# Self attention of a decoder layer: score matmuls on 64-row halves of the array, with four masked key copies per tile

## The chip, the cores and the metric

The kernel runs on one core of a Trainium2 chip. The metric is the time of one execution on the device in microseconds (us); lower is better. The engines are named as the profile names them: PE is TensorE (PEld its weight loads), DVE is VectorE, ACT is ScalarE, POOL is GpSimd, SP is SyncE, which here only issues DMAs. Each engine runs its own instructions in order, and they meet at semaphores.

## The reference

One decoder layer with a layernorm behind each part, on x of 64 sequences x 64 tokens x 256 channels, that is 4096 rows:

```python
x = layernorm(x + self_attention(x, w_q, w_k, w_v, w_o))     # 16 heads of 16 channels, causal, 8-bit rows, ternary weights
x = layernorm(x + cross_attention(x, ctx, ...))              # 8 heads of 8 channels
x = layernorm(x + feed_forward(x, w_gate, w_up, w_down))     # 2:4 sparse
```

The part that matters here is the scores of the self attention:

```python
q = bitlinear(x, w_q).reshape(B, S, H, D).transpose(0, 2, 1, 3)     # H = 16, D = 16, S = 64
attn = einsum('bhsd,bhtd->bhst', q, k) / sqrt(D)
attn = softmax(where(causal, attn, -1e30))
```

## The kernel before

The three parts run one after another, each over all rows. The self attention (`self_attention`) takes 32 tiles of 128 rows, so a tile holds two sequences (`b` = 0 and 1). It is a software pipeline written out by hand. In step j, PE makes the scores of tile j, turns the probabilities of tile j-1 and the outputs of tile j-2, and projects the queries and keys of tile j+2. The steps at the start and at the end are unrolled, and the 22 in the middle (6 to 27) stand in a hardware loop with two steps in its body. Every engine has a `body` in which the order of the work of one step is fixed:

- PE: `scores` (L396 to L404), `turn_o` (L435), `turn_prob` of the first half (L411), `turn_x` (L367, L368), `turn_prob` of the second half, `project_o` (L448), `project_qk` (L378), `weighted` (L423), `project_v` (L389).
- DVE: `softmax` (two row maxima L558, two subtractions L563), `magnitudes_x` (L580), `queries_keys` (L573, copies queries and keys of tile j+2 out of PSUM), `value_scales` (L602), `residual` (L642), `sums_inverse` and `outputs` (L586, L592), `variance_a` (L647), `magnitudes_o` (L597), `variance_b` (L652), then the scales (L610 to L625) and `quantise_o` (L629, L634).
- POOL: the inverse deviation of tile j-2 (L703, L705, L709), the rounded 8-bit rows of tile j+3 (L720, and L724, which writes `xi`), and then the masked key copies of tile j+2 (`kbd`, L733).
- ACT: copies out of PSUM (`xiT` L479, `oiT` L514, `probT` L508, `vz` L493), the exponentials (L501) and the normalised rows (L521).

The 16 heads come as two groups `g` of eight: the 128 channels of a group lie on 128 partitions, 16 per head. To get eight separate products from one contraction over 128 partitions, POOL writes eight copies of the keys, and in copy `hh` only the 16 rows of head `hh` are kept (`headmask[:, hh:hh + 1]` is 1 there and 0 elsewhere). PE first puts the causal mask into a PSUM bank with a matmul against the identity (L398), and then adds, for each of the two sequences, queries times masked keys (L401): 128 rows of contraction, 64 output rows, 512 columns (8 heads x 64 keys), in fp32. The two sequences use the two 64-column halves of the array and the two 64-partition halves of the bank `psS[g]`. The trace shows each fp32 matmul as two instructions. Bank `psS[0]` is announced to DVE (`s_S`) when group 0 is through, bank `psS[1]` when group 1 is.

The waits that the prediction speaks of are these: `scores` waits for `kbd` of its tile (`s_kbd`) and for the subtractions of the tile before (`s_sub`); `turn_x` waits for `xi` from POOL, and for ACT's copy `oiT`, since both use the PSUM tile `psX`; `project_v` waits for `residual` (`s_z`), since both use `psV`; L703 on POOL waits for L652 on DVE (`s_mv`).

Of the kernel before, what the change touches and what calls it, by code (L numbers as in the profile page):

```python
# [9 lines left out]
F32 = mybir.dt.float32  # L10
# [3 lines left out]
ALU = mybir.AluOpType  # L14
# [3 lines left out]
P = 128  # L18
T = 256
SEQ = 64  # L20
# [215 lines left out]
def self_attention(nc, W, x, w_dram, d, x1, late, ctx_in):  # L236

    NT = x.shape[0] // P
    with ExitStack() as ctx:
        wT, step127, headmask, causal1 = quantise_weights(nc, ctx, W, d, w_dram)  # L240

        def sb(name, shape, dt):
            return ctx.enter_context(nc.sbuf_tensor("a_" + name, shape, dt))

        def psum(name, shape, dt):
            return ctx.enter_context(nc.psum_tensor("a_" + name, shape, dt))

        def sem(name):
            return ctx.enter_context(nc.semaphore("a_" + name))
# [21 lines left out]
        xiT = sb("xiT", [P, 2, 2, P], F16)  # L271
        arow = sb("arow", [P, P], F32)
        qkT = sb("qkT", [P, 2, 2, 2, P], F32)
        kbd = sb("kbd", [P, 2, 2, 8, P], F32)
        vz = sb("vz", [P, 2, 2, 8, 34], F32)
        rowmax = sb("rowmax", [P, 2, 8], F32)
        prob = sb("prob", [P, 2, 2, 8, SEQ], F32)
        probT = sb("probT", [P, 2, 8, P], F32)
# [15 lines left out]
        psS = [psum(f"psS{g}", [P, 8, SEQ], F32) for g in range(2)]  # L294
        psP = [psum(f"psP{g}", [P, 4, P], F32) for g in range(2)]
        psO = psum("psO", [P, 512], F32)

        s_init, s_zero = sem("init"), sem("zero")
        s_past_sp, s_past_dve, s_past_pool = W["s_past"]
        s_xin, s_xres = pair("xin"), pair("xres")  # L300
        s_amax, s_mag, s_xscale, s_vscale, s_inv, s_rounded, s_xi = sem("amax"), sem("mag"), sem("xscale"), sem("vscale"), sem("inv"), sem("rounded"), sem("xi")
# [2 lines left out]
        s_S, s_max, s_sub, s_exp = sem("S"), sem("max"), sem("sub"), sem("exp")  # L304
# [7 lines left out]
        def run(eng, body):  # L312
            pipeline(eng, body, NT, ahead=3, behind=3)
# [40 lines left out]
        @block.tensor  # L354
        def _(pe):
            pe.wait_ge(s_init, 4)

            def turn_x(t):

                pe.wait_ge(s_xi, t.n + 1)  # L360

                if t.since(1):
                    pe.wait_ge(s_arow, t.n)
                if t.since(4):
                    pe.wait_ge(s_oiT, t.n - 3)
                for a in range(2):
                    pe.transpose(psX16[:, a * P:a * P + P], xi[:, t.k, a * P:a * P + P], W["ident16"][:, :])  # L367
                pe.matmul(psX[:, 256:256 + P], scales[:, 1 - t.k, MAG, 0:1].to_broadcast([P, P]), W["ident"][:, :], start=True,  # L368
                          stop=True).then_inc(s_x, 1)

            def project_qk(t):
                pe.wait_ge(s_xiT, t.n + 1)
                if t.since(1):
                    pe.wait_ge(s_qkT, t.n)
                for i in range(2):
                    for g in range(2):
                        for a in range(2):
                            mm = pe.matmul(psQK[:, i, g, :], wT[:, i, a, g * P:g * P + P], xiT[:, t.k, a, :],  # L378
                                           start=(a == 0), stop=(a == 1))
                mm.then_inc(s_qk, 1)  # L380

            def project_v(t):

                if t.since(1):
                    pe.wait_ge(s_vz, t.n)
                if t.since(3):
                    pe.wait_ge(s_z, t.n - 2)
                for a in range(2):
                    mm = pe.matmul(psV[:, 0, :], xiT[:, t.k, a, :], wT[:, 2, a, :], start=(a == 0), stop=(a == 1))  # L389
                mm.then_inc(s_v, 1)  # L390

            def scores(t):
                pe.wait_ge(s_kbd, t.n + 1)
                for g in range(2):
                    if t.since(1):
                        pe.wait_ge(s_sub, 2 * (t.n - 1) + g + 1)  # L396

                    pe.matmul(psS[g][:, :, :].rearrange("p h t -> p (h t)"), identb[:, :],  # L398
                              causal[:, :, :].rearrange("p h t -> p (h t)"), start=True, stop=False, skip_group_check=True)
                    for b in range(2):  # L400
                        mm = pe.matmul(psS[g][b * SEQ:(b + 1) * SEQ, :, :], qkT[:, t.k, 0, g, b * SEQ:(b + 1) * SEQ],  # L401
                                       kbd[:, t.k, g, :, b * SEQ:(b + 1) * SEQ], start=False, stop=True,
                                       skip_group_check=True)
                    mm.then_inc(s_S, 1)  # L404

            def turn_prob(t, i):
                pe.wait_ge(s_exp, 2 * t.n + i + 1)
                if t.since(1):
                    pe.wait_ge(s_PT, 2 * (t.n - 1) + i + 1)
                for pr in range(4):  # L410
                    mm = pe.transpose(psP[i][:, pr, :], prob[:, t.k, i, 2 * pr:2 * pr + 2, :].rearrange("p h t -> p (h t)"),  # L411
                                      W["ident"][:, :])
                mm.then_inc(s_P, 1)

            def weighted(t):
                pe.wait_ge(s_vz, t.n + 1)
                if t.since(1):
                    pe.wait_ge(s_o, t.n)
                for i in range(2):
                    pe.wait_ge(s_PT, 2 * t.n + i + 1)  # L420
                    for pr in range(4 * i, 4 * i + 4):
                        for b in range(2):
                            mm = pe.matmul(psO[b * SEQ:(b + 1) * SEQ, pr * 34:pr * 34 + 34],  # L423
                                           probT[:, t.k, pr, b * SEQ:(b + 1) * SEQ], vz[:, t.k, b, pr, :],
                                           start=True, stop=True, skip_group_check=True)
                mm.then_inc(s_O, 1)

            def turn_o(t):
                pe.wait_ge(s_oi, t.n + 1)

                pe.wait_ge(s_arow, t.n + 4 if t.at(3).there() else NT)
                if t.since(1):
                    pe.wait_ge(s_oiT, t.n)
                for a in range(2):
                    mm = pe.transpose(psX16[:, a * P:a * P + P], oi[:, a * P:a * P + P], W["ident16"][:, :])  # L435
                mm.then_inc(s_oT, 1)

            def project_o(t):
                pe.wait_ge(s_oiT, t.n + 1)

                if t.at(2).there():
                    pe.wait_ge(s_vz, t.n + 3)
                elif t.at(1).there():
                    pe.wait_ge(s_vz, t.n + 2)
                if t.since(1):
                    pe.wait_ge(s_z, t.n)
                for a in range(2):
                    mm = pe.matmul(psV[:, 1, :], oiT[:, a, :], wT[:, 3, a, :], start=(a == 0), stop=(a == 1))  # L448
                mm.then_inc(s_Y, 1)

            def body(it):
                if it.there():
                    scores(it)
                if it.at(-2).there():
                    turn_o(it.at(-2))
                if it.at(-1).there():
                    turn_prob(it.at(-1), 0)
                if it.at(2).there():
                    turn_x(it.at(2))
                if it.at(-1).there():  # L460
                    turn_prob(it.at(-1), 1)
                if it.at(-2).there():
                    project_o(it.at(-2))
                if it.at(2).there():
                    project_qk(it.at(2))
                if it.at(-1).there():
                    weighted(it.at(-1))
                if it.at(1).there():
                    project_v(it.at(1))

            run(pe, body)
# [220 lines left out]
        def _(pool):  # L692

            nc.gpsimd.memset(vz[:, :, :, :, :], 0.0).then_inc(s_zero, 1)

            def body(it):
                t = it.at(-2)
# [13 lines left out]
                t = it.at(3)  # L711
# [13 lines left out]
                t = it.at(2)  # L725
                if t.there():

                    pool.wait_ge(s_qkT, t.n + 1)
                    if t.since(2):
                        pool.wait_ge(s_S, 2 * (t.n - 1))  # L730
                    pool.sem_inc(s_past_pool, 1)
                    for hh in range(8):
                        ins = nc.gpsimd.tensor_scalar(kbd[:, t.k, :, hh, :], qkT[:, t.k, 1, :, :], headmask[:, hh:hh + 1],  # L733
                                                      1.0, ALU.mult, ALU.mult)
                    ins.then_inc(s_kbd, 1)

            run(pool, body)


# [1000 lines left out]
```

## Time and profile before

| | |
|---|---|
| time, median of 3 runs | 1194.51 us (1194.27 to 1194.96) |
| span of the profiled execution, first to last instruction | 1191.9 us |
| time of the profiled execution | not listed apart from its span |
| PE / DVE / ACT / POOL busy, share of the span | 89% / 78% / 54% / 56% |
| mean granted TensorE clock, share of 2.4 GHz | 0.976 |

The self attention fills the span from about 15 us to 270 us, and it is the only part that the change touches. A busy share is a mean over three parts with different limits, so what the change is worth is read from the self attention's own steps. A row of the timeline gives start and length in us, the engine, the line, the operation with its output and inputs, the count, and in brackets the idle time of that engine before it and what ended it.

### The profile page before, as it was taken

How to read it: one execution, taken by the hardware profiler on the slowest of the kernel's cores; microseconds unless marked ns; L12 is line 12 of the kernel's file. 1: busy time of each engine (PE TensorE's matmuls, PEld its weight loads, DVE VectorE, ACT ScalarE, POOL GpSimd, SP SyncE). 2: the span in 40 equal slices, each digit the busy share in tenths (PEclk: the TensorE clock that was granted, in tenths of full speed). 3: DMA queues.
4: the chain of work that ended last, by engine and by line, in shares of the span. 5: the costliest groups of instructions: out<-in, count | busy, mean ns of one | idle time of the engine just before them, and what ended most of it. 6: DMA issues, size and time to landing. Idle time of an engine off the chain costs nothing. (4 is left out here: it accounts for less than half of the span.)

```text
span 1191.9 us, 28654 instructions
## 1 busy us (share of the span) xinstructions
PE 1064.8 (89%) x8018; PEld 594.3 (50%) x8018; DVE 935.3 (78%) x2146; ACT 640.5 (54%) x1405; POOL 663.8 (56%) x1223
## 2 busy tenths in 40 slices
PE   2988888874998999999999999999979999999984
PEld 1455444443444545544544544544435566566653
DVE  4888888973777877878878878878848889889882
ACT  1677777751666766766767767766741122212211
POOL 2777777746665676676666666666201342432342
PEclk9999999986999999999999999999989999999998
DMA  2111111211223121111121121111130011011101
GB/s 71 40 58 53 53 53 53 62 55 38 82 74 93 52 55 49 51 56 48 52 56 47 52 56 48 51 53 43 33 98 18 18 36 54 18 54 54 36 18 35
DMA packets 78916, 60.27 MB, mean 51 GB/s; under 512 B 14736, under 2 KB 77584, under 8 KB 78864
## 3 DMA queue, kind: packets, MB, share of 16 engines
q1 hardware_dynamic: 78864, 59.63, 17.2%
q8 instruction: 27, 0.44, 0.2%
q14 instruction: 25, 0.20, 0.1%
HBM read 34.15 MB, written 12.58 MB: 39 GB/s over the span
## 5 line engine op out<-in xcount | busy, mean ns | idle before, releaser
L1155 DVE TENSOR_REDUCE b_rowmax<-b_psS 128x2 f32<-128x512 f32 x512 | 340.4, 685 | 117.1 <-PE b_psS L915 115.0
L1087 ACT ACTIVATE b_prob<-b_psT 128x512 f32<-128x512 f32 x512 | 298.6, 598 | 93.2 <-PE b_psT L947 91.2
L1286 POOL TENSOR_SCALAR b_qbd<-b_dense,w_headmask 96x256 f16<-96x256 f16 x512 | 239.8, 487 | 107.6 <-DMA b_dense<-b_parts 107.6
L915 PE MATMUL b_psS<-b_dense,b_qbd 96*128 96x256 f16 x1024 | 200.3, 277 | 12.4 <-POOL b_qbd L1286 10.7
L947 PE MATMUL b_psT<-b_qbd,b_dense 97*128 97x512 f16 x512 | 195.4, 382 | 1.1 <-DMA b_qbd<-b_shiftT 1.1
L1641 POOL TENSOR_TENSOR c_h<-c_h,c_key 128x512 f32<-128x512 f32 x64 | 79.2, 1270 | 201.2 <-DVE c_key L1590 201.2
L961 PE MATMUL b_psO<-b_prob,b_vaug 128*32 128x256 f32 x2048 | 163.6, 391 | 0.2 <-ACT b_prob L1087 0.2
L1515 ACT ACTIVATE c_th<-c_psG 128x512 f32<-128x512 f32 x64 | 38.2, 597 | 206.4 <-PE c_psG L1458 206.4
L915 PEld LDWEIGHTS b_psS<-b_dense,b_qbd 96*128 96x128 f16 x1024 | 79.5, 98 | 106.2 <-issue 65.2
L1469 PE MATMUL c_psD<-w_wd,c_h 128*128 128x256 f32 x512 | 116.5, 387 | 9.0 <-POOL c_h L1641 9.0
L733 POOL TENSOR_SCALAR a_kbd<-a_qkT,a_headmask 128x256 f32<-128x256 f32 x256 | 116.9, 478 | 0.0
L1469 PEld LDWEIGHTS c_psD<-w_wd,c_h 128*128 128x128 f32 x512 | 99.0, 195 | 24.2 <-POOL c_h L1641 9.8
L1458 PE MATMUL c_psG<-c_xT,c_gparts 128*128 128x512 f16 x384 | 94.6, 383 | 3.8 <-DVE c_xT L1549 3.8
L1458 PE MATMUL c_psU<-c_xT,c_uparts 128*128 128x512 f16 x384 | 94.3, 382 | 0.0
L961 PEld LDWEIGHTS b_psO<-b_prob,b_vaug 128*32 128x32 f32 x2048 | 40.3, 108 | 82.0 <-issue 59.3
L1292 POOL TENSOR_TENSOR b_ropes<-b_swapped,w_sin 128x512 f32<-128x512 f32 x32 | 40.6, 1269 | 58.3 <-ACT b_swapped L1109 58.3
L401 PE MATMUL a_psS<-a_kbd,a_qkT 128*64 128x512 f32 x256 | 70.1, 626 | 0.0
L1556 DVE SCALAR_TENSOR_TENSOR c_sg<-c_th,c_psG 128x512 f32<-128x512 f32 x64 | 43.6, 681 | 32.3 <-ACT c_th L1515 32.3
L1079 ACT ACTIVATE b_shiftT<-b_psN 8x128 f16<-8x128 f16 x128 | 34.0, 266 | 58.4 <-PE b_psN L931 57.3
L1458 PEld LDWEIGHTS c_psG<-c_xT,c_gparts 128*128 128x128 f16 x384 | 37.6, 98 | 48.8 <-DVE c_xT L1549 4.4
L1458 PEld LDWEIGHTS c_psU<-c_xT,c_uparts 128*128 128x128 f16 x384 | 37.9, 99 | 46.2 <-issue 1.7
L947 PEld LDWEIGHTS b_psT<-b_qbd,b_dense 97*128 97x128 f16 x512 | 49.6, 97 | 10.9 <-DMA b_qbd<-b_shiftT 2.8
(144 smaller groups left out, 1808.8 us busy)
## 6 DMA issues: line engine op xcount, KB each, us to landing
b_dense<-b_parts SPq DMA_DIRECT2D x384, 32.0 KB, 1.9
a_xin<-in_x_dram SPq DMA_DIRECT2D x32, 128.0 KB, 2.1
a_xres<-in_x_dram SPq DMA_DIRECT2D x32, 128.0 KB, 2.0
x_dram<-w_a_xout SPq DMA_DIRECT2D x32, 128.0 KB, 1.9
w_b_xin<-x_dram SPq DMA_DIRECT2D x32, 128.0 KB, 2.1
w_b_cin<-in_ctx_dram SPq DMA_DIRECT2D x32, 128.0 KB, 2.1
b_xres<-x_dram SPq DMA_DIRECT2D x32, 128.0 KB, 2.0
x_dram<-w_b_xout SPq DMA_DIRECT2D x32, 128.0 KB, 1.9
```

The costliest lines, as they stand in the source:

```text
L401: mm = pe.matmul(psS[g][b * SEQ:(b + 1) * SEQ, :, :], qkT[:, t.k, 0, g, b * SEQ:(b + 1) * SEQ], kbd[:, t.k, g, :, b * SEQ:(b + 1) * SEQ], ...
L733: ins = nc.gpsimd.tensor_scalar(kbd[:, t.k, :, hh, :], qkT[:, t.k, 1, :, :], headmask[:, hh:hh + 1], 1.0, ALU.mult, ALU.mult)
L915: mm = pe.matmul(psS[h % 2][:, tt, :], qbd[0:96, t.k, b, g, hh, tt * P:tt * P + P], dense[0:96, t.k, b, g, 1, :], start=True, stop=True)
L947: pe.matmul(psT[c % 2][:, :, :].rearrange("p a t -> p (a t)"), dense[0:97, t.k, b, g, 1, st * P:st * P + P], qbd[0:97, t.k, b, g, 2 * pr:2 ...
L961: mm = pe.matmul(psO[g][32 * hh:32 * hh + 32, 0:T], vaug[:, t.k, b, st, 4 * g + hh, :], prob[:, q, hh // 2, hh % 2, :], start=(st == 0), s ...
L1087: act.activation(prob[:, c // 2, c % 2, :, :], psT[c % 2][:, :, :], ACT.Exp, scale=SCALE_B).then_inc(s_exp, 1)
L1155: nc.vector.tensor_reduce(rowmax[:, b, h // 4, h % 4, :], psS[h % 2][:, :, :], AX.X, ALU.max).then_inc(s_max, 1)
L1286: ins = nc.gpsimd.tensor_scalar(qbd[0:96, t.k, b, g, hh, :], dense[0:96, t.k, b, g, 0, :], W["headmask"][0:96, hh:hh + 1], 1.0, ALU.mult, ...
L1458: mm = pe.matmul(ps[j % 2][:, :], w[:, wp, a, j, blk, :], xT[:, t.k, xp, a, :], start=(a == 0 and wp == xp), stop=(a == 1 and wp == 1))
L1469: mm = pe.matmul(psD[c // 2][:, c % 2, :], h[:, t.k, blk, j, c * P:c * P + P], wd[:, blk, j, :], start=(blk == 0 and j == 0 and c % 2 == 0 ...
L1556: nc.vector.scalar_tensor_tensor(out=sg[:, j % 2, :], in0=th[:, j % 2, :], scalar=1.0, in1=psG[j % 2][:, :], op0=ALU.add, op1=ALU.mult).th ...
L1641: ins = nc.gpsimd.tensor_tensor(h[:, t.k, blk, j, :], h[:, t.k, blk, j, :], key[:, j, :], ALU.mult)
```

## The change

The 128 rows of the contraction are split into two halves `i` of 64 rows, which hold four heads each. POOL writes four masked copies of the keys instead of eight: copy `hh` keeps head `hh` in the upper half and head `hh + 4` in the lower. The mask for it is made once at the start from the old one (`headmask4`). A score matmul takes 64 rows of queries and of keys, and gives 64 output rows and 256 columns (4 heads x 64 keys); there are eight of them per tile (group, sequence, half) where there were four of twice the columns. Half `i` writes into bank `psS[i]`, so a bank now holds heads of both groups and is complete only when group 1 is through. Both causal masks are written ahead of all score matmuls. `weighted` reads its heads in the new order, with the same count of matmuls.

```diff
-        kbd = sb("kbd", [P, 2, 2, 8, P], F32)
+        headmask4 = sb("headmask4", [P, 4], F32)
+        kbd = sb("kbd", [P, 2, 2, 4, P], F32)
...
-        s_init, s_zero = sem("init"), sem("zero")
+        s_init, s_zero, s_mask = sem("init"), sem("zero"), sem("mask")
...
                     pe.matmul(psS[g][:, :, :].rearrange("p h t -> p (h t)"), identb[:, :],
                               causal[:, :, :].rearrange("p h t -> p (h t)"), start=True, stop=False, skip_group_check=True)
+                for g in range(2):
                     for b in range(2):
-                        mm = pe.matmul(psS[g][b * SEQ:(b + 1) * SEQ, :, :], qkT[:, t.k, 0, g, b * SEQ:(b + 1) * SEQ],
-                                       kbd[:, t.k, g, :, b * SEQ:(b + 1) * SEQ], start=False, stop=True,
-                                       skip_group_check=True)
-                    mm.then_inc(s_S, 1)
+                        for i in range(2):
+                            rows, cols = slice(64 * i, 64 * i + 64), slice(b * SEQ, (b + 1) * SEQ)
+                            mm = pe.matmul(psS[i][cols, 4 * g:4 * g + 4, :], qkT[rows, t.k, 0, g, cols],
+                                           kbd[rows, t.k, g, :, cols], start=False, stop=(g == 1), skip_group_check=True,
+                                           tile_position=(64 * i, b * SEQ))
+                            if g == 1 and b == 1:
+                                mm.then_inc(s_S, 1)
...
-                    for pr in range(4 * i, 4 * i + 4):
+                    for pp in range(4):
+                        pr = 4 * (pp // 2) + 2 * i + pp % 2
                         for b in range(2):
                             mm = pe.matmul(psO[b * SEQ:(b + 1) * SEQ, pr * 34:pr * 34 + 34],
-                                           probT[:, t.k, pr, b * SEQ:(b + 1) * SEQ], vz[:, t.k, b, pr, :],
+                                           probT[:, t.k, 4 * i + pp, b * SEQ:(b + 1) * SEQ], vz[:, t.k, b, pr, :],
                                            start=True, stop=True, skip_group_check=True)
...
             nc.gpsimd.memset(vz[:, :, :, :, :], 0.0).then_inc(s_zero, 1)
+            nc.gpsimd.tensor_tensor(headmask4[:, :], headmask[:, 0:4], headmask[:, 4:8], ALU.add).then_inc(s_mask, 1)
+            pool.wait_ge(s_mask, 1)
...
-                    for hh in range(8):
-                        ins = nc.gpsimd.tensor_scalar(kbd[:, t.k, :, hh, :], qkT[:, t.k, 1, :, :], headmask[:, hh:hh + 1],
+                    for hh in range(4):
+                        ins = nc.gpsimd.tensor_scalar(kbd[:, t.k, :, hh, :], qkT[:, t.k, 1, :, :], headmask4[:, hh:hh + 1],
                                                       1.0, ALU.mult, ALU.mult)
```

## Rows read from the trace of the kernel before

**Rows 1.** The page: the whole span.

```profile
span 1191.9 us, 28654 instructions
```

**Rows 2.** Line 642 alone, 69.5 to 230 us: durations, first and last start.

```profile
L642 DVE SCALAR_TENSOR_TENSOR a_z<-a_psV,a_oscale,a_xres x22: 472/476/477, 75.7 to 228.7; 128x256 f32<-128x256 f32 x22
```

**Rows 3.** Waits, 69.5 to 229.8 us: total us, times, longest.

```profile
DVE a_qkT L573 <- PE a_psQK L378: 11.3, 22, 0.6
...
PE a_psX L367 <- POOL a_xi L724: 4.3, 11, 0.4
...
PE a_psS L398 <- POOL a_kbd L733: 2.8, 11, 0.3
PE a_psX L367 <- ACT a_oiT L514: 2.2, 11, 0.2
```

**Rows 4.** Timeline of steps 17 and 18, from 148.6 us.

```profile
148.68 0.48 DVE L642 SCALAR_TENSOR_TENSOR a_z<-a_psV,a_oscale,a_xres 128x256 f32<-128x256 f32 x1
...
149.30 0.38 PE L389 MATMUL a_psV<-a_wT,a_xiT 128*128 128x256 f16 x2 [0.44 <-DVE a_z L642]
...
149.52 0.38 PE L398 MATMUL a_psS<-a_causal,a_identb 128*128 128x512 bf16 x1
...
149.83 1.08 PE L401 MATMUL a_psS<-a_kbd,a_qkT 128*64 128x512 f32 x4
...
150.35 0.17 DVE L652 BATCH_NORM_AGGREGATE a_mv<-a_stats 128x2 f32<-128x6 f32 x1
...
150.79 0.19 POOL L703 TENSOR_SCALAR a_rstd<-a_mv 128x1 f32<-128x1 f32 x1 [1.43 <-DVE a_mv L652]
...
150.84 0.39 PE L398 MATMUL a_psS<-a_causal,a_identb 128*128 128x512 bf16 x1
...
151.74 1.28 DVE L558 TENSOR_REDUCE a_rowmax<-a_psS 128x8 f32<-128x512 f32 x2
...
152.17 0.29 PE L435 MATMUL a_psX<-w_ident,a_oi 128*128 128x128 f16 x2
...
152.84 0.40 POOL L724 TENSOR_SCALAR a_xi<-a_rounded 128x256 f16<-128x256 f32 x1 [0.20 <-POOL a_rounded L720]
...
153.22 3.65 POOL L733 TENSOR_SCALAR a_kbd<-a_qkT,a_headmask 128x256 f32<-128x256 f32 x8
...
153.30 0.28 PE L367 MATMUL a_psX<-w_ident,a_xi 128*128 128x128 f16 x2 [0.40 <-POOL a_xi L724]
...
155.10 0.69 DVE L573 TENSOR_TENSOR a_qkT<-a_psQK,a_arow 128x512 f32<-128x512 f32 x1 [0.55 <-PE a_psQK L378]
...
155.83 0.48 DVE L642 SCALAR_TENSOR_TENSOR a_z<-a_psV,a_oscale,a_xres 128x256 f32<-128x256 f32 x1
...
157.05 0.39 PE L398 MATMUL a_psS<-a_causal,a_identb 128*128 128x512 bf16 x1 [0.23 <-POOL a_kbd L733]
```

**Rows 5.** Timeline of the step before, from 140 us.

```profile
141.23 0.47 DVE L642 SCALAR_TENSOR_TENSOR a_z<-a_psV,a_oscale,a_xres 128x256 f32<-128x256 f32 x1
...
142.50 0.39 PE L398 MATMUL a_psS<-a_causal,a_identb 128*128 128x512 bf16 x1 [0.27 <-POOL a_kbd L733]
...
145.33 0.40 POOL L724 TENSOR_SCALAR a_xi<-a_rounded 128x256 f16<-128x256 f32 x1 [0.20 <-POOL a_rounded L720]
...
146.09 0.27 PE L367 MATMUL a_psX<-w_ident,a_xi 128*128 128x128 f16 x2 [0.20 <-ACT a_oiT L514]
```

**Rows 6.** Timeline of PE in the cross attention, from 500.3 us.

```profile
500.33 0.64 PE L961 MATMUL b_psO<-b_prob,b_vaug 128*32 128x256 f32 x8
```

**Rows 7.** Waits, 27 to 41.4 us, the start of the self attention.

```profile
DVE a_rowmax L558 <- PE a_psS L401: 3.5, 3, 2.3
...
PE a_psS L398 <- POOL a_kbd L733: 1.4, 2, 0.8
```

**Rows 8.** Waits, 229.8 to 257.5 us, its last tiles.

```profile
DVE a_rowmax L558 <- PE a_psS L401: 1.3, 4, 0.4
```

**Rows 9.** Busy time by stretch: PE, PEld, DVE, ACT, POOL, then granted clock.

```profile
69.50:229.80 160.30, 141.64 (x1496) 79.42 (x1496) 142.77 (x419) 116.65 (x265) 121.24 (x286) 1.00 0.18 54
```

## The prediction, made before the run

> **What bounds the kernel now.** I read the page first, for the span [rows 1], and then the self attention alone. In the hardware loop of 22 steps PE is busy 141.6 of 160.3 us, DVE 142.8, POOL 121.2 [rows 9]: no engine is full, so a chain that runs through several of them must set the pace. The pace is the distance from one residual (L642) to the next: 22 of them lie between 75.7 and 228.7 us, so 153.0 / 21 = 7.286 us a step [rows 2]. The waits show two kinds of steps taking turns: in 11 steps the turning of x (L367) waits for POOL's xi, in 11 for ACT's copy oiT; in 11 steps the scores (L398) wait for the key copies [rows 3]. So I walked the timeline of one step of each kind and added up every closed chain. A chain that comes back to the same line n steps later allows no step shorter than its length over n.
>
> Chain A, through POOL's small work. Residual at 148.68, mean and variance at 150.35, POOL from 150.79 to the end of xi at 152.84 + 0.40 = 153.24, L367 at 153.30, queries and keys, next residual at 155.83 [rows 4]. That is 7.15 us for one step, with no gap that another engine fills. Neither the scores nor the key copies are in it. The step before took 148.68 - 141.23 = 7.45, but there xi was ready at 145.73 and L367 started at 146.09 [rows 5]; with the same 0.06 from xi to L367 it could have started 0.30 sooner, which gives 7.15 again.
>
> Chain B, through PE's order of work. Scores at 142.50, L367 at 146.09 (3.59), residual at 148.68 (2.59), values L389 at 149.30 (0.62), next scores at 149.52 (0.22) [rows 4, 5]: 7.02 us. It holds the scores, 149.52 to 152.17 = 2.65 [rows 4].
>
> Chain C, through the key copies. Residual 148.68, and behind xi on POOL the copies, which end at 153.22 + 3.65 = 156.87 (8.19 later); scores at 157.05 (0.18) [rows 4]; then 3.59 and 2.59 as above to a residual. The sum is 14.55 over two steps, 7.28 a step. That is the measured pace, so C is the chain that binds, and A stands only 0.13 behind it.
>
> DVE by itself: it idles 11.3 us in 22 steps before L573 [rows 3], 0.51 a step, so its own work would allow 7.286 - 0.51 = 6.77.
>
> **The change, part by part.** Key copies: four instructions of the same shape instead of eight, 3.65 / 8 x 4 = 1.83 us less of POOL a step. POOL then waits longer for L652 (it already waits 1.43 before L703 [rows 4]), so nothing on POOL starts sooner except what reads the copies. If C were still the longest, this alone would give 0.91 a step.
>
> Score matmuls: two rounds (one for each of the two instructions of an fp32 matmul) of 512 columns on two column halves take 1.08 [rows 4]; two rounds of 256 columns on four column strips take 0.64 [rows 6]. So 256 columns of a round cost 0.22, and 0.20 is fixed, most of it the end of the pipeline. The new code has 16 instructions of 256 columns. No row shows two row halves at work, so the bounds are: four tiles side by side, as the strips of [rows 6] are, 4 rounds, 0.20 + 0.88 = 1.08; only the column halves side by side, 8 rounds, 1.96; no overlap, 16 rounds, 3.72; a gain beyond four tiles is excluded, since there are four. I take four, because the four strips of [rows 6] are the nearest row. One group took half of 2.65, 1.33, with one causal matmul; the second causal matmul behind the first adds at most the 0.31 from L398 to L401 [rows 4], I take 0.25. New scores: 1.33 + 0.25 = 1.58, which is 1.07 less. With 8 rounds it is 2.46, with 16 it is 4.22.
>
> The 0.31 for 512 bf16 columns, where 256 fp32 columns cost 0.22, hints at 0.09 for going from the whole array to halves. If every one of the 16 new instructions, each on another tile than the one before, paid that, 16 x 0.09 = 1.4 would come on top, 3.0 in all. The Trainium skill (TensorEngine Tiling (Array Packing), Key Properties) says that a change of the tiling mode drains the engine, that a change of tile within a mode does not, and that different tiles run in parallel. By that page the scores have two such changes a tile where they had four, and the sum is 1.58.
>
> Both banks complete together: the row maxima (L558) start 2.22 behind the scores [rows 4]. The new scores end at 1.58 and the result is seen some 0.2 later, at 1.78, so DVE does not wait; with 8 rounds it would wait 0.44, still inside its 0.51. If that cover were gone, each 0.1 would be a 0.1 of DVE's chain. PE's second causal matmul now waits ahead of all scores for the second subtraction of the tile before; the row maxima end at 151.74 + 1.28 = 153.02, the two subtractions behind them read as much and so end near 154.3 (an estimate), 2.7 us before the next scores at 157.05 [rows 4]. The new order in `weighted` has the same count of matmuls and costs nothing. The mask and its wait on POOL stand once ahead of the loop, behind a memset, where POOL waits for DVE's first scales: one small instruction, hidden, at most some 0.4 us if not. SP's queue is not touched.
>
> **The sum.** After the change B is 7.02 - 1.07 = 5.95, C is (14.55 - 2 x 0.91 - 1.07) / 2 = 5.83, DVE 6.77, and A is still 7.15. What is late next is xi, in every step: the pace becomes 7.15, not 6, and the gain 7.286 - 7.15 = 0.136 a step. There are 21 such distances in the hardware loop, and seven more at its two sides behave alike: 28 x 0.136 = 3.8 us.
>
> At the start, chain A is not yet closed. The scores wait 1.4 us in two steps for key copies, and the row maxima 3.5 in three for the scores, of which 2.3 is the first bank of the first tile [rows 7]. The 1.4 and the other 1.2 overlap in part: I take 2.0 of 2.6 (bounds 0.8, one of the waits alone, and 2.6). At the end no x is left to turn, so A is gone too, and the row maxima wait 1.3 us in four tiles for the second bank [rows 8], which both banks' earlier end removes: I take 1.0 (bounds 0.3 and 1.5).
>
> 3.8 + 2.0 + 1.0 = 6.8 us less. The profile gives a span of 1191.9 [rows 1], which becomes 1185.1; the median of the runs is 1194.5, 2.6 more, which I take as lying around the span and unchanged. Forecast: 1194.5 - 6.8 = 1187.7 us, 0.6% faster. A measurement of this kernel can tell about 0.2%, 2.4 us, from no change. The forecast's own range, from the bounds of start and end and 0.1 to 0.17 for the step, is 1184.7 to 1190.
>
> **Rivals.** 1. Only column halves overlap (8 rounds). B is 7.02 - 0.19 = 6.83, below A, so the loop still gains 3.8; the start and the end keep about half of their 3.0. 1189.2. Chance 0.11.
>
> 2. The other side: the row halves do not overlap and neither do the columns (scores 4.22), or each change of tile drains (3.0). B becomes 8.59 or 7.37. For it speaks that no row shows row halves; against it [rows 6]. It decides from the point where B passes 7.286, scores of 2.92 us. With 16 rounds, 1.30 a step in B; the row maxima, at 4.4 instead of 2.22 behind the scores, add 2.2 to DVE's 6.77, so 8.95, 1.66 x 28 = 47: about 1241. With drains about 1197. Chance 0.08 together.
>
> 3. The waits shift and the loop keeps its pace: DVE now gets no bank early, PE waits elsewhere, and only the start's and a part of the end's 2.0 are left: 1192.5, within 0.2%. Against it: chain A has no gap and the waits of C are named in the rows. Chance 0.06.
>
> 4. A is shorter than I read it, since its pieces were spaced by C, and DVE is the bound: 6.77, 0.52 x 28 = 14.5, and 3 more: 1177. Chance 0.04. Of DVE the Trainium skill (TensorEngine Tiling (Array Packing), PSUM Bottleneck) says that tiling speeds up TensorE but not the emptying of PSUM, which can become the bound. The rows put DVE's bound at 6.77, under A, so by that page too the TensorE saving in the loop would be lost, only later than A loses it.
>
> 5. The clock. PE is busy 88% of the loop at a granted clock of 1.00 [rows 9]; without 22 x 1.07 us it is 118 of 157, 75%. If the clock fell to its lower level, 1.2 GHz, PE's 5.4 us a step would be 10.7, some 100 us more in all: 1290. No row of the loop shows it at that share. Chance 0.02.
>
> The forecast has 0.69. The range 1184.5 to 1191.0 holds the forecast's and rival 1, about 8 in 10. Faster by over 0.2%: nearly all of the forecast, rivals 1 and 4, 0.83; within 0.2%: 0.08; slower: 0.09.
>
> **What the profile after would show.** The step is 7.15 and L367 waits for L724 in all steps and never for oiT; the wait of L398 for L733 is gone; eight copies become four, 1.83 us; L398 to L435 is 1.6, with the score matmuls four at a time; DVE's idle time before L573 shrinks to about 0.4. Wrong would be: L398 to L435 above 2.7, a row maximum that waits for PE in each step, or a granted clock under 1.00 before the last tiles.

## The result, and the profile after

| | before | after |
|---|---|---|
| median of 4 runs | 1194.39 us (1191.53 to 1194.96) | 1187.19 us (1186.39 to 1188.37) |
| ratio, 95% interval | | 0.9947 [0.9933, 0.9961] |
| span of the profiled execution | 1191.9 us | 1186.8 us |

The change makes the kernel 0.5% faster: 7.2 us by the medians, where 6.8 were forecast. The profiled execution of the changed kernel took 1188.37 us, the slowest of its four, so the two spans differ by only 5.1.

Lines have moved: the residual is now L650, the causal mask L401, the scores L407, `turn_x` L370, `turn_o` L443, the copy of queries and keys L581, `xi` L734 and the key copies L743. First the residuals of the hardware loop and the busy times of nearly the same stretch (PE, PEld, DVE, ACT, POOL, then the granted clock), the counterparts of [rows 2, 9]:

```profile
span 1186.8 us, 29039 instructions
...
L650 DVE SCALAR_TENSOR_TENSOR a_z<-a_psV,a_oscale,a_xres x22: 473/476/479, 73.3 to 223.7; 128x256 f32<-128x256 f32 x22
...
69.50:226.00 156.50, 119.22 (x1672) 82.25 (x1672) 140.98 (x415) 116.72 (x264) 80.63 (x197) 1.00 0.18 55
```

22 residuals from 73.3 to 223.7 are 150.4 / 21 = 7.16 us a step, from 7.28. PE's share fell from 88% to 76% and POOL's from 76% to 52%, the clock stayed at its upper level of 2.4 GHz, and of all that work only 0.12 us a step reached the end. The waits of the same stretch, to be laid beside [rows 3], say why:

```profile
POOL a_rstd L713 <- DVE a_mv L660: 64.3, 22, 3.0
...
PE a_psX L443 <- DVE a_oi L642: 13.3, 22, 0.7
...
PE a_psX L370 <- POOL a_xi L734: 12.9, 22, 0.7
DVE a_qkT L581 <- PE a_psQK L381: 11.0, 22, 0.6
```

`turn_x` waits for `xi` in all 22 steps and never for `oiT`; the wait for the key copies is gone. POOL now stands idle 2.9 us a step ahead of L713, where it waits for DVE. The timeline of one step shows where the freed time lies, beside [rows 4]:

```profile
144.97 0.48 DVE L650 SCALAR_TENSOR_TENSOR a_z<-a_psV,a_oscale,a_xres 128x256 f32<-128x256 f32 x1
...
145.59 0.38 PE L392 MATMUL a_psV<-a_wT,a_xiT 128*128 128x256 f16 x2 [0.44 <-DVE a_z L650]
...
145.81 0.59 PE L401 MATMUL a_psS<-a_causal,a_identb 128*128 128x512 bf16 x2
...
146.33 1.10 PE L407 MATMUL a_psS<-a_kbd,a_qkT 64*64 64x256 f32 x16
...
147.08 0.19 POOL L713 TENSOR_SCALAR a_rstd<-a_mv 128x1 f32<-128x1 f32 x1 [2.96 <-DVE a_mv L660]
...
148.03 1.28 DVE L566 TENSOR_REDUCE a_rowmax<-a_psS 128x8 f32<-128x512 f32 x2
...
148.17 0.29 PE L443 MATMUL a_psX<-w_ident,a_oi 128*128 128x128 f16 x2 [0.74 <-DVE a_oi L642]
...
149.14 0.40 POOL L734 TENSOR_SCALAR a_xi<-a_rounded 128x256 f16<-128x256 f32 x1 [0.20 <-POOL a_rounded L730]
...
149.51 1.84 POOL L743 TENSOR_SCALAR a_kbd<-a_qkT,a_headmask 128x256 f32<-128x256 f32 x4
...
149.60 0.29 PE L370 MATMUL a_psX<-w_ident,a_xi 128*128 128x128 f16 x2 [0.70 <-POOL a_xi L734]
...
152.12 0.48 DVE L650 SCALAR_TENSOR_TENSOR a_z<-a_psV,a_oscale,a_xres 128x256 f32<-128x256 f32 x1
...
152.74 0.38 PE L392 MATMUL a_psV<-a_wT,a_xiT 128*128 128x256 f16 x2 [0.43 <-DVE a_z L650]
153.35 0.60 PE L401 MATMUL a_psS<-a_causal,a_identb 128*128 128x512 bf16 x2 [0.22 <-issue]
```

From 145.81 to the end of the scores at 146.33 + 1.10 = 147.43 it is 1.62 us, where the old scores took 2.65 to the start of `turn_o`. PE then idles 0.74 until DVE has the outputs of the tile ahead ready (L642), and 0.70 more until `xi` comes: the time that PE saves stands there as two waits. The copies end at 151.35, two microseconds ahead of the next L401. DVE's row maxima start when DVE comes to them, not when the scores are there.

The distances between residuals, summed by stretch, set the profiles side by side (times of L642 and L650 from the two timelines; the forecast by its own terms, 0.136 a step, 2.0 and 1.0):

| stretch | before | after | change | forecast |
|---|---|---|---|---|
| to the first residual | 47.26 | 44.61 | -2.65 | -2.0 |
| first to fifth, 4 steps | 28.48 | 28.74 | +0.26 | -0.54 |
| fifth to 26th, 21 steps | 152.96 | 150.38 | -2.58 | -2.86 |
| 26th to last, 6 steps | 37.54 | 34.89 | -2.65 | -1.4 |
| last residual to the end of the span | 925.66 | 928.17 | +2.51 | 0 |

The self attention ends 7.62 us sooner. The last row has the same code in both kernels. In the 14 profiles of this study it lies between 923.3 and 928.7, so one pair of spans says little there, and the 2.51 is not a cost of the change that these runs could show. (The seven profiles with the new scores average 926.9 and the seven with the old 924.9; whether the change costs something there stays open.) In this profile a part of it has a name: the granted clock is 0.91 between 320 and 340 us, where it is 1.00 in the profile of before.

### The profile page after: what moved, and what is told of

Its sections match the earlier page's. It is cut to its first block and busy times, and to the rows that moved or that the text cites. A ratio compares the mean times of both kernels' runs of the same rounds, so it can differ in the third digit from the quotient of the medians.

```text
span 1186.8 us, 29039 instructions
## 1 busy us (share of the span) xinstructions
PE 1033.7 (87%) x8274; PEld 599.5 (51%) x8274; DVE 933.1 (79%) x2146; ACT 641.0 (54%) x1405; POOL 605.9 (51%) x1096
## 5 line engine op out<-in xcount | busy, mean ns | idle before, releaser
L743 POOL TENSOR_SCALAR a_kbd<-a_qkT,a_headmask 128x256 f32<-128x256 f32 x128 | 58.8, 478 | 0.1
L713 POOL TENSOR_SCALAR a_rstd<-a_mv 128x1 f32<-128x1 f32 x32 | 6.1, 190 | 95.3 <-DVE a_mv L660 95.3
```

## The experiments

Each experiment is told with its median, and with its ratio to runs of the kernel before on the same chip. "Step" is the mean distance of residuals in the hardware loop: 7.28 before, 7.16 after.

**Are the key copies the limit of the loop?** The forecast said so: chain C has 7.28, and A, the next, 7.15. If that holds, four copies alone, in the old kernel, bring 7.15. The tiles ahead of the loop keep eight.

```diff
-                    for hh in range(8):
+                    for hh in range(8 if it.lo == it.hi and t.lo < 2 else 4):
```

> The kernel before, with its old score matmuls, but POOL writes only copies 0 to 3 of the eight from tile 2 on (heads 4 to 7 of each group then use the copies of tiles 0 and 1, so their scores are not the reference's). My theory: the steps of the loop are bound by chain A through POOL's small work and xi once the copies no longer bind, so the step falls from 7.28 to 7.15 us, L367 waits for xi in every step, L398 no longer waits for L733, and the whole is 3 to 4.5 us less than before. Rival, the score matmuls on PE are what the change gained by: then the step stays at 7.28 and the time within 1 us of before. Rival, POOL's work is what binds: 1.83 us less of it makes the step 6.4 and the whole 20 us or more faster.

Measured: 1191.27 us, 0.9981 [0.9970, 0.9992], and a step of 7.28, in turns of 7.15 and 7.43 as before. So my theory that the copies alone hold the loop fell. The time that is gained (2.4 us) lies in the last tiles: in the two profiles 0.96 us there is waits for copies (below), and 1.88 is in the last two distances, where the granted clock fell at another moment (5.85 and 5.91 us at a mean of 0.73 and 0.50 before, 4.70 and 5.18 at 1.00 and 0.89 here). PE's weight loads in this run, two steps in a row:

```profile
149.13 0.13 PEld L389 LDWEIGHTS a_psV<-a_wT,a_xiT 128*128 128x128 f16 x2 [0.52 <-issue]
149.28 0.10 PEld L398 LDWEIGHTS a_psS<-a_causal,a_identb 128*128 128x128 bf16 x1
...
156.28 0.13 PEld L389 LDWEIGHTS a_psV<-a_wT,a_xiT 128*128 128x128 f16 x2 [0.51 <-issue]
156.96 0.10 PEld L398 LDWEIGHTS a_psS<-a_causal,a_identb 128*128 128x128 bf16 x1 [0.55 <-issue]
```

From `project_v` to the scores it takes 0.15 in one step and 0.68 in the next, and the second gap is put down to "issue": no semaphore, no data. The loop body holds two steps, and between these two instructions PE jumps back to its head. The branch itself stands in the trace of the kernel before, from 69.5 to 229.8 us (L70 is the loop; the durations are the shortest, the median and the longest in ns):

```profile
L70 PEldq COMPARE_BRANCH  x11: 83/215/236, 83.7 to 229.4; - x11
...
L70 ACTq COMPARE_BRANCH  x10: 45/45/55, 84.0 to 215.2; - x10
```

PE's compare-and-branch takes 0.215 us, and with the register instructions beside it the jump lies open between two instructions of PE's chain. In the kernel before the same gap between the matmuls was 0.60 (157.05 in [rows 4], behind an L389 at 156.45), and the profile put it down to the copies. Copies and jump ended almost together, and the row names one.

Now the other limit alone, and then both. Written out without a loop, PE's program has no jump:

```diff
-            run(pe, body)
+            for n in range(-3, NT + 3):
+                body(It(n, n % 2, n, n, NT))
```

> The kernel before with PE's program of the self attention written out, so that PE has no loop branch at all; the other engines keep their loops, and the work is the same. If two limits stood side by side before (the branch ahead of the scores in every second step, and the copies), the copies still hold the scores and the step stays at 7.20 to 7.28 us. If the branch alone was the limit: 7.15, with L367 waiting for xi in every step.

Measured: 1192.06 us, 0.9978 [0.9965, 0.9991], a step of 7.23 (7.15 and 7.30). The scores now wait for copies in every step, so this is as far as the copies allow. Then with the edit of the first experiment on top:

> The same with only copies 0 to 3 written from tile 2 on (scores of heads 4 to 7 of each group are not the reference's). With two limits side by side both are now gone and chain A is left: 7.15 us a step, L367 waits for xi in every step, with the old score matmuls. If the score matmuls themselves bind, whatever the branch and the copies do: 7.28.

Measured: 1188.42 us, 0.9948 [0.9928, 0.9967], a step of 7.17. Waits of PEld in the two runs from 69.5 to 226 us, first the unrolled one:

```profile
PEld a_psS L398 <- POOL a_kbd L734: 6.3, 22, 0.4
```

and then the one with half the copies too:

```profile
PEld a_psX L367 <- POOL a_xi L725: 13.5, 22, 0.7
```

The first waits for copies in every step; in the second that wait is gone, and `turn_x` waits for `xi` in every step, as in the changed kernel, though the scores are the old ones. Four kernels, then: 7.28 with both limits, 7.28 without the copies', 7.23 without the jump, 7.17 without either. Two limits stood side by side: the jump set the pace, and the copies stood 0.06 us a step behind it.

I had first tried to take the jump off that place by cutting PE's loop body elsewhere, ahead of `turn_x`:

```diff
-                if it.there():
-                    scores(it)
-                if it.at(-2).there():
-                    turn_o(it.at(-2))
-                if it.at(-1).there():
-                    turn_prob(it.at(-1), 0)
...
+                if it.at(1).there():
+                    scores(it.at(1))
+                if it.at(-1).there():
+                    turn_o(it.at(-1))
+                if it.there():
+                    turn_prob(it, 0)
```

> The kernel before, with PE's step cut at another place: the back edge of the hardware loop no longer falls between project_v and scores but ahead of turn_x, where PE waits anyway; the sequence of PE's work is the same. New theory: in every second step the branch of the loop holds PE's scores back by 0.4 us (project_v to scores 0.60 instead of 0.22), so chain B is 7.42 there and 7.02 in the other step, and the score matmuls are what bound the loop before; chain C, through the copies, came out equal by chance. Then moving the edge alone leaves the step at 7.26 to 7.28, since the copies end at the same instant. If the branch alone was the limit: 7.15. If the branch costs nothing: 7.28 here and in the next run too.

Measured: 1191.85 us, 0.9975 [0.9961, 0.9989], a step of 7.25 (7.15 and 7.35). The scores still wait for copies: between the weight loads of L389 and L398 it takes 0.59 us in one step and 0.35 in the next, where it was 0.15 above. With half the copies on top:

> The kernel before with the back edge moved as in the run before and only copies 0 to 3 written from tile 2 on (scores of heads 4 to 7 of each group are not the reference's). New theory: both limits are gone and only chain A is left, 7.15 us a step with the old score matmuls, and L367 waits for xi in every step. If the branch costs nothing, the step stays at 7.28 as with half the copies alone.

Measured: 1191.86 us, 0.9982 [0.9964, 1.0000], a step of 7.25. No help, and no verdict: `turn_x` is on chain A, and the jump ahead of it now lengthens A. Behind the jump L367 starts 0.23 us after the end of `xi` (144.79 behind 144.56), in the other step 0.05, so 7.35 remains for a new reason. That is why the loop was written out instead.

**Which part brings the step down, and do four tiles run at a time because of the order?** The new scores with eight copies, of which the second four repeat the first and are not read:

```diff
-        kbd = sb("kbd", [P, 2, 2, 4, P], F32)
+        kbd = sb("kbd", [P, 2, 2, 8, P], F32)
...
-                                           kbd[rows, t.k, g, :, cols], start=False, stop=(g == 1), skip_group_check=True,
+                                           kbd[rows, t.k, g, 0:4, cols], start=False, stop=(g == 1), skip_group_check=True,
...
-                    for hh in range(4):
-                        ins = nc.gpsimd.tensor_scalar(kbd[:, t.k, :, hh, :], qkT[:, t.k, 1, :, :], headmask4[:, hh:hh + 1],
+                    for hh in range(8):
+                        ins = nc.gpsimd.tensor_scalar(kbd[:, t.k, :, hh, :], qkT[:, t.k, 1, :, :], headmask4[:, hh % 4:hh % 4 + 1],
```

> The changed kernel, with POOL writing eight copies as before (the second four repeat the first and are not read). My theory: chain C is (14.55 - 1.07) / 2 = 6.74, still under chain A, so the step stays at 7.15 us as in the changed kernel; only the start gives back up to 1 us, about 1188. Rival, the gain comes from the copies: the step goes back to 7.28 and the time to 1192 or more.

Measured: 1189.41 us, 0.9962 [0.9946, 0.9977], a step of 7.16, as with four copies. PE's waits in the loop:

```profile
PE a_psX L370 <- POOL a_xi L734: 12.9, 22, 0.7
...
PE a_psS L401 <- POOL a_kbd L743: 8.5, 22, 0.6
```

The copies end just ahead of the scores again. In the steps with the jump that adds nothing, since the weight loads stand 0.60 us apart there with four copies too; in the other steps the scores wait some 0.35 us. That costs nothing: PE would otherwise wait longer for `oi` and `xi`. The first residual stands at 45.50, between 47.26 and 44.61, so of the 2.65 us at the start the scores would bring 1.76 and the copies 0.89. That split is of one profile each and not resolved: the first residual lies between 46.42 and 48.14 in the seven profiles with the old scores, and between 44.21 and 44.85 in the six with the new scores and four copies.

Then the order of the 16 score matmuls: first the halves outermost, then one tile of the array after another.

```diff
-                for g in range(2):
-                    for b in range(2):
-                        for i in range(2):
+                for i in range(2):
+                    for g in range(2):
+                        for b in range(2):
```

> The changed kernel with the loop over the row halves outermost, so the two halves no longer alternate. If the engine only overlaps neighbours in program order, the scores take 8 rounds, 2.46 us instead of 1.6 from L401 to L443; if each tile has a queue of its own, about 1.6 still. My theory of the loop: with 2.46 chain B is 6.83, still under chain A at 7.15, so the step does not change and the whole is within 1.5 us of the changed kernel. Rival, TensorE's time counts in the loop: 0.86 us more a step, 20 us or more slower than the changed kernel.

Measured: 1186.84 us, 0.9948 [0.9933, 0.9962], a step of 7.16. The scores take 1.11 us.

```diff
-                for g in range(2):
+                for i in range(2):
                     for b in range(2):
-                        for i in range(2):
+                        for g in range(2):
```

> The changed kernel with each tile of the array given its two matmuls (four instructions) one behind the other before the next tile has its turn. If the engine overlaps only neighbours in program order, 13 to 16 rounds of 0.22 us follow each other, the scores take 3.5 to 4.2 us, which is over the 2.9 from which chain B binds: step 8.0 to 8.9 us, the whole 20 to 50 us slower than before. If tiles have queues of their own and the engine looks ahead, the scores stay at 1.6 and the time at 1187.

Measured: 1187.29 us, 0.9947 [0.9930, 0.9965], a step of 7.16. The scores of one tile in this last run, in PE's timeline:

```profile
146.24 1.11 PE L407 MATMUL a_psS<-a_kbd,a_qkT 64*64 64x256 f32 x16
```

1.11 us, where one tile after another was to take 3.5 to 4.2. The expectation fell: in the single records the first four instructions start at 146.239, 146.252, 146.265 and 146.279, and the next at 146.506. The records do not name the tile of the array, but the one that announces bank `psS[0]`, the eighth of the 16 in the program, is the fourteenth to start. So the four that start together are one of each tile and not neighbours in the program: the four tiles run side by side in all three orders of issue. Among these matmuls PE does not start its work in program order, as the description of the engines at the top of this text has it.

**Is chain A what holds the changed kernel?** A holds POOL's inverse deviation (L713 to L719), which stands ahead of `xi` and itself waits for DVE. Moved behind `xi`, ahead of the copies, it leaves A:

```diff
-                t = it.at(-2)
-                if t.there():
-                    pool.wait_ge(s_mv, t.n + 1)
...
-                                            ALU.mult).then_inc(s_nm, 1)
                 t = it.at(3)
                 if t.there():
...
                     nc.gpsimd.tensor_scalar(xi[:, t.k, :], rounded[:, :], -ROUND, 1.0, ALU.add, ALU.mult).then_inc(s_xi, 1)
+                t = it.at(-2)
+                if t.there():
+                    pool.wait_ge(s_mv, t.n + 1)
...
+                                            ALU.mult).then_inc(s_nm, 1)
                 t = it.at(2)
```

> The changed kernel, with POOL's three small instructions for the deviation (L713 to L719) moved behind xi and ahead of the copies. If chain A is what binds the changed kernel, it gets about 0.8 us shorter (the rounding then waits for the scale, not for the three), 6.4, and DVE's own work is next: step 6.75 to 6.85 instead of 7.16, the whole 7 to 10 us faster than the changed kernel, about 1179. If chain A only seems to bind and another does, the step stays within 0.05 of 7.16.

Measured: 1178.52 us, 0.9861 [0.9834, 0.9888], a step of 6.78 (6.59 and 7.00 in turns). Chain A was the limit. The next one came out at the 6.77 that the forecast read for DVE, but it is not DVE's own work alone. From 69.5 to 213.5 us DVE waits for PE in every second step, the one of 7.00:

```profile
DVE a_qkT L581 <- PE a_psQK L381: 2.9, 11, 0.3
```

DVE's own work is less, as the last experiment shows. The same move in the kernel before:

> The same move in the kernel before. There chain B (7.42 and 7.02) and chain C (7.28) bind, and the copies end no sooner, so the step falls at most to 7.22 and likely stays at 7.28; the time stays within 2 us of before. If chain A bound already before the change, the step falls to 6.8 here too.

Measured: 1219.85 us, 1.0205 [1.0182, 1.0228]. It was to change nothing, and costs 25 us. The waits from 69.5 to 226 us, and PE's share around one of them (columns as above, granted clock third from the end):

```profile
PE a_psS L401 <- POOL a_kbd L733: 16.5, 10, 1.7
```

```profile
136.00:138.00 2.00, 1.57 (x38) 1.16 (x35) 1.71 (x6) 1.98 (x4) 2.00 (x6) 1.00 0.00 0
138.00:140.00 2.00, 0.35 (x3) 0.29 (x5) 1.93 (x9) 1.50 (x5) 1.36 (x4) 0.98 0.42 131
140.00:142.00 2.00, 2.00 (x7) 0.14 (x3) 0.96 (x3) 0.00 (x0) 1.54 (x4) 0.50 0.23 66
142.00:144.00 2.00, 2.00 (x10) 0.62 (x10) 0.46 (x2) 0.00 (x0) 1.89 (x5) 0.66 0.00 0
144.00:146.00 2.00, 1.80 (x20) 1.40 (x19) 1.98 (x4) 1.72 (x5) 2.00 (x5) 1.00 0.00 0
```

```profile
137.68 0.38 PE L389 MATMUL a_psV<-a_wT,a_xiT 128*128 128x256 f16 x2 [0.42 <-DVE a_z L642]
139.38 0.10 PEld L398 LDWEIGHTS a_psS<-a_causal,a_identb 128*128 128x128 bf16 x1 [1.61 <-issue]
```

The eight copies now start 1.4 us behind the end of `xi` (135.58, `xi` ends at 134.22) where they started at once, so chain C is longer, and PE waits for it in every second step: 1.33 us, from the end of L389 at 138.06 to the causal matmul, whose weights load at 139.38. (The 1.65 of the row runs on to L401, since the record of that causal matmul is missing.) By itself that gives a pair of 6.76 and 7.95, 7.36 on average, as the first two distances show, unrolled and at full clock with a wait of 1.02. In the loop the clock falls to its lower level, 1.2 GHz, right behind each of these waits, the scores then take 1.79 instead of 1.08 a bank, and the pair becomes 6.85 and 10.1. One edit, 8.7 us better by the medians in the kernel after and 25 worse in the one before: what it is worth hangs on the room that four copies leave on POOL.

**Why did the first steps gain nothing?** In the changed kernel DVE waits for the rows `xin` in two of them. SP's queue and DVE around the first, and the wait from 44 to 62 us:

```profile
45.55 2.04 SPq L347 DMA_DIRECT2D w_wqs<-in_wqs_dram  x2
47.64 1.24 SPq L347 DMA_DIRECT2D w_wk<-in_wk_dram  x2
48.99 0.52 SPq L331 DMA_DIRECT2D a_xin<-in_x_dram  x1
...
51.22 0.42 DVE L588 TENSOR_REDUCE a_amax<-a_xin 128x1 f32<-128x256 f32 x1 [1.17 <-DMA a_xin<-in_x_dram]
```

```profile
DVE a_amax L588 <- DMA a_xin<-in_x_dram: 1.8, 2, 1.2
```

SP issues tables for later parts (L347) ahead of `xin`, 3.4 us in this step. The self attention's steps now begin 2.65 us sooner, and run into that queue. With the inverse deviation moved as above, and the late tables issued in the last steps instead:

```diff
-                k = it.n + 2 if it.lo == it.hi else 8
-                if 0 <= k < 8:
+                k = 8 if it.lo != it.hi else it.n + 2 if it.n < 2 else it.n - NT + 8
+                if 0 <= k < 8 and (it.n < 2 or k >= 4):
```

> The changed kernel with the three small POOL instructions behind xi as in the earlier run (1178.5 us), and with the last ten loads of later tables, which SP issued in steps 2 to 4 ahead of the next rows of x, moved to its steps 28 to 30. If SP's queue is what held up steps 3 and 4 of the changed kernel (L588 waits 1.8 us for a_xin there), that wait goes and 1 to 2 us with it, about 1177; the loop stays at 6.80. If the wait has another cause, the time stays at 1178.5.

Measured: 1178.13 us, 0.9876 [0.9856, 0.9896]. The wait for `xin` is gone, and the four first steps take 26.65 us where they took 27.72 with the tables in their place. That microsecond is seen in the trace; in the medians (1178.52 on another chip) it is not resolved.

Last, the same kernel with the self attention of every engine written out, in place of the hardware loop:

```diff
         def run(eng, body):
-            pipeline(eng, body, NT, ahead=3, behind=3)
+            for n in range(-3, NT + 3):
+                body(It(n, n % 2, n, n, NT))
```

> The same with the self attention of all engines written out, no hardware loop. The steps that were written out before took 6.5 to 6.6 us in the run with the three instructions moved, against 6.80 in its loop; if loop branches and waits on registers make that difference, 21 x 0.2 = 4 to 5 us more are gone, about 1172. If the difference is that of the start and the end only, 1177.

Measured: 1170.57 us, 0.9800 [0.9783, 0.9816], a step of 6.56 (one distance of 6.64 apart), where the loop had 6.59 and 7.00. All engines lost their loops at once, so the run does not say whose jump it was. This is the best version, 2.0% faster than before. Its busy times between 71 and 208 us show what is left:

```profile
71.00:208.00 137.00, 109.84 (x1576) 77.63 (x1572) 134.05 (x398) 110.80 (x251) 77.20 (x188) 1.00 0.21 62
```

DVE is busy 134.05 of 137.00 us, 98%, and waits for nobody. Its own work is 134.05 / 137 x 6.56 = 6.42 us a step, and it allows a pace of 6.56, not the 6.77 of the forecast.

## Why the prediction was right, and where its steps were not

**The size and the next limit: right.** Forecast 1187.7, measured 1187.19. The pace went to 7.16, for 7.15, and stopped there because of chain A: `xi` is awaited in every step, taking POOL's small work out of A brings 6.78, and the old kernel without its two limits stops at the same 7.17. Rivals 3 (the loop keeps its pace), 4 (DVE already binds) and 5 (the clock, 1.00 in the loop) did not happen.

**The cost of the scores: right.** 1.62 against 1.58 (from L401 to L443 it is 2.36, since L443 now waits 0.74 for DVE), four tiles at a time, in rounds of 0.216 for the 0.22 that the strips of [rows 6] gave. Rivals 1 and 2 did not happen. The Trainium skill (TensorEngine Tiling (Array Packing), Key Properties) lets different tiles run in parallel and a change of tile pass without a drain; the 16 instructions on four tiles inside 1.10 to 1.11 us, in three orders, agree.

**The copies: right in price, 1.84 for 1.83.** They save nothing in the middle of the loop. Elsewhere they do: perhaps 0.89 of the start (one profile each), and in the last tiles the waits that the half-copied kernel lost, distances 7.04, 7.08, 5.70 and 5.96 that became 6.99, 6.89, 5.53 and 5.41, 0.96 together.

**"C is the chain that binds": wrong.** The step that failed is the 7.02 for chain B. Its gap of 0.22 between `project_v` and the scores came from a step whose code is in one piece [rows 4]; in the next step PE jumps back to the head of its loop, and the gap is 0.60. B is then 7.02 + 0.38 = 7.40 there, and with A's 7.15 in the step between, two steps take 14.55, the same as the 14.55 read for C. With the jump gone two steps took 14.46, so C was the shorter of the two. The releaser in [rows 3] hid it. The Trainium skill (Advanced Engine Details and Errata, Control Flow Timing) gives about 108 ns for a compare-and-branch. Measured here were 215 ns on PE, 45 on ACT and POOL and 56 on DVE, and these count. On PE the whole jump costs 0.38 us from matmul to matmul and 0.53 between weight loads. The forecast survived by luck: the new scores take 1.07 from B and C alike. Half the change, the copies alone, would have been forecast 2.9 us too fast in the loop (21 x 0.136).

**Start and end: right in kind, the start too small in size.** The start gave 2.65 for 2.0, just above its bound of 2.6. The end gave 2.65 for 1.4 (1.0 and three steps' 0.41): 0.96 by the copies; 0.49 by the scores (5.53 to 5.28 and 5.41 to 5.17 against the kernel with half the copies); and 1.20 in one distance, 5.85 to 4.65, where the granted clock averaged 0.73 in the profile of before and 0.92 in the one after. The last part is a matter of when the clock falls, not of the scores: with the same new scores in another order that distance was 5.48 and 5.52, at 0.78 and 0.74. Without it the end gave 1.45. The split between copies and scores depends on which is taken first: the new scores with eight copies have 6.99, 6.89, 5.40 and 5.76 there.

**"SP's queue is not touched": true of the code, wrong of the time.** The four first steps were to gain 0.54 and lost 0.26: steps that begin sooner meet transfers that do not. The misses at the start (-0.65), in the first steps (+0.80), in the loop (+0.28) and at the end (-1.25) nearly cancel, 0.8 us in all. It is in part luck that the median came within 0.5 us of the forecast.

**DVE's idle time before L581: wrong.** It was to fall from 0.51 to about 0.4 and is 0.50 (11.0 / 22). L381, for which it waits, hangs on chain A itself. DVE's whole idle time fell, from 17.5 us of 160.3 in [rows 9] to 15.5 of 156.5, but not there. The 6.77 for DVE itself was too long: it took off only the wait before L573, where [rows 9] have 142.77 us of work in 22 steps, 6.49 a step. Either lies below A, so the sum did not feel it.

## What to carry to other kernels

Walk every closed chain through every kind of step, the one with the loop's back edge too; a wait names only what came last, so a second limit of nearly the same length stands behind it unseen. Where two limits are nearly equal, taking one away gives little or nothing and taking both gives only the distance to the third: here 1.07 us less of PE and 1.83 less of POOL a step became 0.12, and a move of three small instructions on POOL brought three times as much. That move is good only with room on its engine, so the order in which improvements are made decides how each one looks.

## What the runs showed of the hardware that was not expected

- Matmuls on different 64x64 tiles start 5 to 21 ns apart, four at a time, in all three orders that were tried: 16 of them, 64 rows and 256 fp32 columns each, took 1.10 us in the order of the change and 1.11 in the two others.
- The back edge of PE's hardware loop puts 0.38 us between two matmuls (0.61 against 0.22 from L392 to L401 in the changed kernel). Its compare-and-branch takes 0.215 us on PE and 0.045 to 0.056 on ACT, POOL and DVE. Written out on all engines, the self attention's step went from 6.78 to 6.56.
- In the kernel before with the inverse deviation moved, the granted clock fell to half, 1.2 GHz, once in every two steps, each time within 1.3 us of the end of a wait of PE of 1.33 us. The changed kernel's loop, in which PE waits at most 0.75 us at a time, kept 1.00 throughout.
